# Turning two heads at once, and gathering the narrow products, in both attention passes of a macaron block

## What was changed

Each transposition in both passes takes 128 columns (two heads) where it took 64 (one head), so a pass has half as many transposes. Their result fills all 128 partitions of the bank, and ScalarE copies it out in two halves, even heads and odd heads, as many copies of the same size as before. In the scores pass the items fall from twelve to six: four with transposes after slots 0, 2, 4 and 6, and two with score products after slots 8 and 10, each of these filling both banks. In the values pass the items fall from eight to six: transposes ahead of slots 0 and 1, both groups that turn back ahead of slot 4, both that apply the weights ahead of slot 6. The semaphore counts follow.

```diff
--- before.py
+++ after.py
@@ -1147,7 +1147,8 @@
             x_tiles = self.x1.rearrange("(i p) h -> i p h", p=P)
             row = lambda a, n: a[n] if isinstance(n, int) else a[bass.ds(n, 1)].rearrange("o p h -> (o p) h")
             GROUPS = HEADS
-            TB = 8
+            TB = 4
+            COPIES = 2
 
             block = ctx.enter_context(nc.Block())
 
@@ -1176,9 +1177,11 @@
                     store(n)
                 sp.wait_ge(pt_stored, NT * 16)
 
+            slots = (0, 2, 4, 6, 8, 10)
+
             def t_source(b):
 
-                return b // 4, b % 4 * 4
+                return b // 2, b % 2 * 8
 
             @block.tensor
             def _(pe):
@@ -1196,28 +1199,30 @@
                         m, h0 = t_source(s)
                         if s == 0:
                             pe.wait_ge(q_turn, n + 1)
-                        if s == 4:
+                        if s == 2:
                             pe.wait_ge(k_turn, n + 1)
                         if s >= 2:
-                            self.hold(pe, t_copied, n * TB + (s - 1))
+                            self.hold(pe, t_copied, (n * TB + (s - 1)) * COPIES)
                         elif not first:
                             self.hold(pe, masked, n * 4 + (s - 1))
                         for q in range(4):
-                            mm = nc.tensor.transpose(ps_b[s % 2][0:HD, q * P:(q + 1) * P],
-                                                     qk[m][:, (h0 + q) * HD:(h0 + q + 1) * HD], self.ident[:])
+                            h = h0 + 2 * q
+                            mm = nc.tensor.transpose(ps_b[s % 2][:, q * P:(q + 1) * P],
+                                                     qk[m][:, h * HD:(h + 2) * HD], self.ident[:])
                         mm.then_inc(t_done, 1)
                     else:
-                        g0 = (s - TB) * 4
                         if s == TB:
-                            pe.wait_ge(t_copied, n * TB + TB)
-                        if s >= TB + 2:
-                            pe.wait_ge(masked, n * 4 + (s - TB - 1))
-                        for q in range(4):
-                            at = slice((g0 + q) * 8, (g0 + q + 1) * 8)
-                            mm = nc.tensor.matmul(ps_b[s % 2][:, q * P:(q + 1) * P],
-                                                  qk_t[0][:, at, :].rearrange("d t h -> d (t h)"),
-                                                  qk_t[1][:, at, :].rearrange("d t h -> d (t h)"), start=True, stop=True)
-                        mm.then_inc(sc_done, 1)
+                            pe.wait_ge(t_copied, (n * TB + TB) * COPIES)
+                        else:
+                            pe.wait_ge(masked, n * 4 + 2)
+                        for b in range(2):
+                            for q in range(4):
+                                g = (s - TB) * 8 + b * 4 + q
+                                at = slice(g * 8, (g + 1) * 8)
+                                mm = nc.tensor.matmul(ps_b[b][:, q * P:(q + 1) * P],
+                                                      qk_t[0][:, at, :].rearrange("d t h -> d (t h)"),
+                                                      qk_t[1][:, at, :].rearrange("d t h -> d (t h)"), start=True, stop=True)
+                            mm.then_inc(sc_done, 1)
 
                 def tile(t, first=False, last=False):
                     pe.wait_ge(xlo_done, t.n + 1)
@@ -1235,8 +1240,8 @@
                             mm.then_inc(q_done, 1)
                         if s == 15:
                             mm.then_inc(k_done, 1)
-                        if not first and s < TB + 4:
-                            item(t.n - 1, s, isinstance(t.n, int) and t.n == 1)
+                        if not first and s in slots:
+                            item(t.n - 1, slots.index(s), isinstance(t.n, int) and t.n == 1)
                         if s == 7 and not last:
                             turn_x(t.n + 1)
 
@@ -1246,7 +1251,7 @@
                 tile(At.const(2))
                 pairs(pe, 3, NT - 2, tile)
                 tile(At.const(NT - 1), last=True)
-                for s in range(TB + 4):
+                for s in range(len(slots)):
                     item(NT - 1, s)
 
             @block.scalar
@@ -1260,8 +1265,10 @@
                     for b in range(TB):
                         m, h0 = t_source(b)
                         act.wait_ge(t_done, n * TB + (b + 1))
-                        nc.scalar.copy(qk_t[m][:, :, h0:h0 + 4].rearrange("d t h -> d h t"),
-                                       ps_b[b % 2][0:HD, :].rearrange("d (h t) -> d h t", h=4)).then_inc(t_copied, 1)
+                        for odd in range(2):
+                            nc.scalar.copy(qk_t[m][:, :, h0 + odd:h0 + 8:2].rearrange("d t h -> d h t"),
+                                           ps_b[b % 2][odd * HD:(odd + 1) * HD, :].rearrange("d (h t) -> d h t", h=4)
+                                           ).then_inc(t_copied, 1)
 
                 def exp(n):
                     act.wait_ge(shifted, n + 1)
@@ -1307,7 +1314,7 @@
                         dve.wait_ge(k_turn, n)
                     if not first:
 
-                        dve.wait_ge(t_done, n * TB + (4 * m + 4 - TB))
+                        dve.wait_ge(t_done, n * TB + (2 * m + 2 - TB))
                     src = ps_qk[m][:].rearrange("p (h f two) -> p h f two", h=HEADS, two=2)
                     dst = qk[m][:].rearrange("p (h two f) -> p h two f", h=HEADS, two=2)
                     tmp = turned[:].rearrange("p (h f) -> p h f", h=HEADS)
@@ -1553,6 +1560,8 @@
                 nc.gpsimd.affine_select(out=quad[:], in_=quad[:], compare_op=ALU.is_ge, fill=0.0, base=Q - 1,
                                         pattern=[[Q, 4], [0, Q]], channel_multiplier=-1).then_inc(quad_step, 1)
 
+            items = ((0,), (1,), (), (), (2, 3), (), (4, 5), ())
+
             @block.tensor
             def _(pe):
                 def turn_x(n, first=False):
@@ -1566,33 +1575,31 @@
                 def item(n, s, first=False):
 
                     out = ps_b[s % 2]
-                    if s < 4:
+                    if s < 2:
                         if s == 0:
                             pe.wait_ge(rows_done, n + 1)
-                        if s >= 2:
-                            self.hold(pe, t_copied, n * 4 + (s - 1))
-                        elif not first:
+                        if not first:
                             self.hold(pe, alo_done, n * 2 + (s - 1))
                         for q in range(4):
-                            h = s * 4 + q
-                            mm = nc.tensor.transpose(out[0:HD, q * P:(q + 1) * P], rows[:, h * HD:(h + 1) * HD], self.ident[:])
+                            h = s * 8 + 2 * q
+                            mm = nc.tensor.transpose(out[:, q * P:(q + 1) * P], rows[:, h * HD:(h + 2) * HD], self.ident[:])
                         mm.then_inc(t_done, 1)
-                    elif s < 6:
+                    elif s < 4:
                         self.hold(pe, t_copied, n * 4 + 4)
                         for q in range(8):
-                            g = (s - 4) * 8 + q
+                            g = (s - 2) * 8 + q
                             mm = nc.tensor.transpose(out[:, q * HD:(q + 1) * HD],
                                                      vals_t[:, g * 8:(g + 1) * 8, :].rearrange("d t h -> d (t h)"),
                                                      self.ident[0:HD, 0:HD])
                         mm.then_inc(u_done, 1)
                     else:
                         pe.wait_ge(u_copied, n * 2 + 2)
-                        if s == 6:
+                        if s == 4:
                             pe.wait_ge(p_done, n * 2 + 1)
-                        if s == 7:
+                        if s == 5:
                             pe.wait_ge(p_done, n * 2 + 2)
                         for q in range(8):
-                            g = (s - 6) * 8 + q
+                            g = (s - 4) * 8 + q
                             for par in range(2):
                                 mm = nc.tensor.matmul(out[par * HD:(par + 1) * HD, q * HD:(q + 1) * HD], vals[:, g, :],
                                                       prob_t[:, g, :, par::2], start=True, stop=True)
@@ -1615,7 +1622,8 @@
                         pe.wait_ge(rows_done, t.n)
                     for s in range(8):
                         if not first:
-                            item(t.n - 1, s, isinstance(t.n, int) and t.n == 1)
+                            for i in items[s]:
+                                item(t.n - 1, i, isinstance(t.n, int) and t.n == 1)
                         h, k0 = s // 4, s % 4 * 2
                         at = slice(h * BANK, (h + 1) * BANK)
                         for k in (k0, k0 + 1):
@@ -1634,8 +1642,8 @@
                 tile(At.const(2))
                 pairs(pe, 3, NT - 2, tile)
                 tile(At.const(NT - 1), last=True)
```

(16 more changed lines are left out.)

## What the kernel has to compute

```python
def _layernorm(x, axis=-1, eps=1e-05):
    m = jnp.mean(x, axis=axis, keepdims=True)
    v = jnp.var(x, axis=axis, keepdims=True)
    return (x - m) / jnp.sqrt(v + eps)
...
    def _L0_attn_ref(x, wq, wk, wv, wo, inv_freq):
...
        B, S, HIDDEN, H = (4, 2048, 1024, 16)
        HD = HIDDEN // H
...
        b, s, _ = x.shape          # here 2, 2048
        q = (x @ wq.T).reshape(b, s, H, HD)
        k = (x @ wk.T).reshape(b, s, H, HD)
        v = (x @ wv.T).reshape(b, s, H, HD)
        q = apply_rope(q, inv_freq)
        k = apply_rope(k, inv_freq)
        scores = jnp.einsum('bshd,bstd->bsht', q, k) / jnp.sqrt(jnp.float32(HD))
        weights = jax.nn.softmax(scores, axis=-1)
        attn = jnp.einsum('bsht,bstd->bshd', weights, v)
        attn = attn.reshape(b, s, HIDDEN)
        return attn @ wo.T
...
    x = L0_attn_x
    x = x + 0.5 * _L0_ffn_ref(_layernorm(x, axis=-1), ...)   # 32 experts, 4 per token
    x = x + _L0_attn_ref(_layernorm(x, axis=-1), L0_attn_wq, L0_attn_wk, L0_attn_wv, L0_attn_wo, L0_attn_inv_freq)
    x = x + 0.5 * _L0_ffn_ref(_layernorm(x, axis=-1), ...)
    return x
```

## The kernel as it stood

| | |
|---|---|
| time, median of 3 (lowest, highest) | 7033.36 us (7029.74, 7036.3) |
| the profiled execution: its own time, its span | 7033.67 us, 7031.9 us |
| mean granted TensorE clock | 0.98 |
| busy share: PE, PEld, DVE, ACT, POOL | 95%, 76%, 62%, 29%, 25% |
| scores pass, steady stretch 2655 to 3645 us: PE, DVE, ACT busy | 985.72, 713.24, 300.65 us of 990; clock 1.00 |
| weights loaded and turned, ramp in and out, 3645 to 3850 us: PE, DVE, ACT busy | 165.59, 94.51, 59.04 us of 205; clock 0.87 |
| values pass, steady stretch 3850 to 4500 us: PE, DVE, ACT busy | 647.15, 313.38, 186.01 us of 650; clock 1.00 |

### Its profile

How to read it: one execution, slowest core, us unless ns; L and a number is a source line. 1 busy time by engine, 2 the same in 40 slices (tenths; PEclk the granted TensorE clock), 3 DMA queues, 4 the chain that set the end, 5 groups by cost and what they waited for, 6 DMA issues and landing times. The chain is left out here.

```text
span 7031.9 us, 115691 instructions
## 1 busy us (share of the span) xinstructions
PE 6689.6 (95%) x32368; PEld 5336.7 (76%) x32369; DVE 4348.6 (62%) x5695; ACT 2057.1 (29%) x2471; POOL 1734.6 (25%) x2036
## 2 busy tenths in 40 slices
PE   5799999999999969999989999969999999999998
PEld 2578887878887857777767777758888888888886
DVE  8676666666767657777764444445656555565654
ACT  5232322223232313232332222222223222232232
POOL 0333333333333310000000000013333343333343
PEclk9899999999999989999989999989999999999999
DMA  8888898788888840000012222256666666766664
GB/s 291 189 171 176 168 193 167 159 176 179 184 174 188 170 113 23 22 27 22 27 58 71 81 81 81 81 130 181 176 168 183 171 172 165 179 179 178 183 182 123
DMA packets 575991, 991.50 MB, mean 141 GB/s; under 512 B 40625, under 2 KB 442545, under 8 KB 567472
## 3 DMA queue, kind: packets, MB, share of 16 engines
q1 hardware_dynamic: 467072, 646.79, 37.9%
q0 software_dynamic: 108864, 344.03, 18.9%
HBM read 731.66 MB, written 281.54 MB: 144 GB/s over the span
## 5 line engine op out<-in xcount | busy, mean ns | idle before, releaser
L743 POOL DMA_INDIRECT m_xg<-normalized_rows,m_x_at x1080 | 1107.6, 1026 | 473.3 <-issue 225.6
L75 PE MATMUL m_ps_g<-m_w_hi,m_x_hi 128*128 128x512 f32 x2112 | 861.3, 408 | 89.3 <-DVE m_x_lo L980 81.1
L75 PE MATMUL m_ps_o<-m_w_hi,m_m_hi 128*128 128x512 f32 x2112 | 841.4, 398 | 16.7 <-DVE m_m_lo L1017 11.3
L77 PE MATMUL m_ps_o<-m_w_hi,m_m_lo 128*128 128x512 f32 x2112 | 840.7, 398 | 0.0
L76 PE MATMUL m_ps_o<-m_w_lo,m_m_hi 128*128 128x512 f32 x2112 | 839.7, 398 | 0.0
L76 PE MATMUL m_ps_g<-m_w_lo,m_x_hi 128*128 128x512 f32 x2112 | 839.2, 397 | 0.0
L77 PE MATMUL m_ps_g<-m_w_hi,m_x_lo 128*128 128x512 f32 x2112 | 838.3, 397 | 0.0
L77 PE MATMUL m_ps_u<-m_w_hi,m_x_lo 128*128 128x512 f32 x2112 | 837.5, 397 | 0.0
L75 PE MATMUL m_ps_u<-m_w_hi,m_x_hi 128*128 128x512 f32 x2112 | 837.1, 396 | 0.0
L76 PE MATMUL m_ps_u<-m_w_lo,m_x_hi 128*128 128x512 f32 x2112 | 836.7, 396 | 0.0
L886 ACT CAST m_w_hi<-m_turned_gate_down 128x1024 fp32r<-128x1024 f32 x512 | 500.1, 1047 | 808.4 <-PE m_ps_o L77 702.2
(11 more groups left out here) (272 smaller groups left out, 11538.4 us busy)
## 6 DMA issues: line engine op xcount, KB each, us to landing
m_nat_gate_down<-n_L_ffn_gate_weight_dram SPq DMA_DIRECT2D x264, 512.0 KB, 10.6
m_nat_up<-in_L_ffn_up_weight_dram SPq DMA_DIRECT2D x264, 512.0 KB
m_nat_gate_down<-n_L_ffn_down_weight_dram SPq DMA_DIRECT2D x128, 512.0 KB, 15.2
turned_down_weights<-m_turned_gate_down SPq DMA_DIRECT2D x32, 2048.0 KB, 17.9
m_turned_gate_down<-turned_down_weights SPq DMA_DIRECT2D x32, 2048.0 KB, 8.7
m_xg<-normalized_rows,m_x_at POOLq DMA_INDIRECT x1080
r_x_rows<-in_L_attn_x_dram SPq DMA_DIRECT2D x8, 2048.0 KB, 8.4
normalized_rows<-r_x_rows SPq DMA_DIRECT2D x8, 2048.0 KB, 6.6
```

The source lines that it names most:

```text
L75: nc.tensor.matmul(out, x_hi, w_hi, start=start, stop=False)
L77: return nc.tensor.matmul(out, x_lo, w_hi, start=False, stop=stop)
L743: nc.gpsimd.indirect_dma_start(xg[:, t.par, b * 256:(b + 1) * 256], None, self.xn.rearrange("n (a h) -> (n a) h", a=4), bass.IndirectOffse ...
```

## A guess before measuring

TensorE was taken to bound the scores pass, a ring outside it the values pass. Scores pass 34 us less and values pass 3: 7033 - 34 - 3 = 6996 us, 8 times in 10 between 6968 and 7016.

## Timing with the edit

The edit saved 0.56% of the run time.

| | before | with the change |
|---|---|---|
| time, median (lowest, highest) | 7034.83 us (7029.74, 7038.09) | 6994.57 us (6991.91, 6998.08) |
| the profiled execution, span | 7031.9 us | 6992.5 us |

The ratio is 0.9944, with a 95% interval of 0.9926 to 0.9961: 40 us faster, where 37 were forecast (6996 us). Head of the page of the kernel after: busy time, share of the span, instructions.

The account below looks back on a forecast made before the run.

Parts of the forecast that it names:

- TensorE paces the scores pass, and four groups of transposes fewer save 1.76 us per tile: Scores pass: TensorE is busy 985.72 of 990 us; four transpose groups fewer, 0.44 us each, save 1.76 us per tile.
- ScalarE's copies from the upper 64 partitions: Risk: these copies or full-width weight loads cost more, the mask stall grows to 2.8 us per tile, about 7050 us; slower 0.03.
- Gathering the score products saves 0.4 us per tile: Scores pass: joining score groups in pairs removes two pairs of edges, about 0.1 us per edge, saving 0.4 us per tile.
- The second group then waits 0.8 us for VectorE's second mask, about 1.0 with the wake-up: Scores pass: the second score item, due at 3110.64, needs the mask ending at 3111.45; TensorE stalls 0.8 us, about 1.0 with wake-up.
- Nothing else: Scores pass: the sum held no cost beyond the stall on the second mask, leaving 1.1 us saved per tile.
- The values pass gives 3 us, as a ring outside TensorE paces it: Values pass: about 1.3 us less TensorE work per 29.5 us tile, but the ring is untouched, so 3 us for the pass.
- the alternative named in the forecast: Values pass: if the ring has slack in most tiles, the pass gives up to 30 us more; no chance of its own.
- the 1.1 us per tile forecast for the scores pass: Scores pass: 2.15 us saved per tile less a stall of about 1.0 leaves 1.1 us, 34 us over 31 tiles.

Follow-up runs that it names:

- A second kernel with the same scores pass: The change, with the values pass's load of the attention weights issued ahead of the stores of the residual and normalized rows: 6926.75 us, ratio 0.9852.

## Looking back

### Why the forecast of 6996 us was right, and which of its steps were off

The main cause of the 40 us is the scores pass, and in it the transposes. TensorE paces that pass, and turning two heads at once makes four groups of transposes of eight per tile: with the change but for the score products, left in four groups, a tile fell from 31.87 to 30.20 us and the kernel to 0.9930 of its time before. Over 31 tiles that is 52 us, of which gathering the score products, where the change put them, took back 16. The values pass gave next to nothing: with its half of the change alone the kernel took 7026.93 us against 7028.41.

Step by step:

1. *TensorE paces the scores pass, and four groups of transposes fewer save 1.76 us per tile.* Right: 1.67 us measured. A group of four still holds TensorE for 0.35 us (3104.81 to 3105.16 after, 3124.01 to 3124.37 before) though each turns twice the columns. The Trainium skill, "TensorE: Matmul & The Clock Gate", section "LDWEIGHTS (loading the stationary operand)", has the load take time by its columns, and by its formula 64 columns more would be, as an estimate, 53 ns each. The trace agrees in kind, with a median load of 110 ns before and 141 after, 31 ns more; none of that shows in what a group holds, as the loads run beside the products (727.54 and 893.80 us busy in the same 920). The forecast had read this from the turn of x, whose full-width transposes already cost 0.1 us each. ScalarE's copies from the upper 64 partitions, named as a risk, take what the lower ones took, 1.04 us.
2. *Gathering the score products saves 0.4 us per tile.* Too small: 0.79 us, from 30.20 us with four groups to 29.41 with two that do not wait. The forecast counted only the edges, about 0.1 us at each end of a group. But eight products back to back also hold TensorE for less than twice four: 1.98 us (3086.73 to 3088.71) against 2 x 1.09.
3. *The second group then waits 0.8 us for VectorE's second mask, about 1.0 with the wake-up.* Right: 0.98 and 0.80 us of idle in turn, released by the mask, in all steady tiles but the first three (0.50, 0.50 and 1.24); and the ordinary tiles with the wait take 30.37 us on average against 29.41 without, 0.96 us. It could be seen ahead of the run by setting the time at which the second group would be due against the time at which the mask ends.
4. *Nothing else.* Missed: seven times in the pass, the wait and the joined group of score products behind it were followed by about 3.4 us at half the granted clock, and that tile took about 32 us, 1.6 more than the 30.37 of the ordinary ones. That is 11 us in all, or 0.36 us per tile, the step from 30.37 to the mean of 30.73 us. With the second group one slot later, the wait and every such stretch were gone, and the kernel took 6951.47 us (0.9889 of before). So the wait with what follows it costs 1.32 us per tile, more than the 0.79 us that gathering gives: where the change put the second group, gathering was a loss of 0.53 us per tile.
5. *The values pass gives 3 us, as a ring outside TensorE paces it.* Right in the mechanism, each step waiting for the one before: projection, residual, normalization, load of the attention weights, expansion, normalization, projection. The 3 us themselves are within the noise: from its first turn of x to its last the pass took 894.8 us before, 891.8 with the change and 889.7 with its half of the change alone. The tile stayed at 29.5 us, and TensorE's idle in a steady stretch of 620 us rose from 2.75 to 28 us. Issuing that one load ahead of the stores opened the ring: the changed kernel then took 6926.75 us and its tile 27.36 us. The work that the change takes from TensorE there was put at 1.3 us per tile and is 1.66 us (29.02 us before and 27.36 after, both with the early load), so the alternative named in the forecast, up to 30 us more if the ring had slack, would have been up to 51 us.

That the 1.1 us per tile forecast for the scores pass was met so closely (1.14 us) is luck, because steps 2 and 4 cancel: 0.39 us too little for the gathering, 0.36 us for the clock that was not foreseen.

### What to carry to other kernels

Before work is taken from the busiest engine, look whether it waits anywhere in the tile, however briefly: in a pass where TensorE showed as busy for 99.6% of the time, waits of 0.2 to 0.3 us in some tiles marked a ring that swallowed all of 1.66 us. The busy share hid most of what the ring cost already, 0.5 us per tile, so it is better read from start to start. When groups are gathered, set the time at which the joined group is due against the time at which the last thing it needs is ready; a slot between them decided here between a loss of 0.5 us and a gain of 0.8 us per tile. And change the ring first: one load moved ahead of two stores was worth 17 us alone and about 65 us on top of this change.

### What the runs showed of the hardware

- In the scores pass with a wait of TensorE of 0.8 to 1.0 us per tile (1.24 once), and eight narrow products behind it (16 instructions in the profile), the granted clock fell from 1.00 to 0.50 (2.4 to 1.2 GHz) in seven of some thirty tiles, 1.8 to 2.6 us after the wait had ended, and for about 3.4 us each time. A second kernel with the same scores pass has seven such tiles too. In these stretches wide products start 0.42 us apart or a little more instead of 0.23. Without the wait, with the second group one slot later and so further from the first, the clock never fell over 880 us. The wait is not enough by itself: in the values pass after, TensorE waits 0.8 us for the expansion and 0.3 us for the normalization in each tile, and the clock stayed at 1.00 over 620 us. What makes the difference is open. The Trainium skill, "TensorE: Matmul & The Clock Gate", section "A second HAM failure mode: psum-queue depth-cycling", tells of a bf16 kernel in which frequent brief idle times between groups of matmuls, as it goes round its PSUM banks, make the clock swing between its two levels. The scores pass agrees with this, with a wait of 0.8 to 1.0 us for a bank in each tile.
- Two groups of small float32 products back to back hold TensorE for 1.98 us where a single one holds it for 1.09.
